# A graph network's attention stage: source and target rows read in place from two and three buffers, no copy of the target rows, another order of steps

## The chip, the cores and the metric

The kernel runs on one core of a Trainium2 chip. The metric is the time of one execution in microseconds (us), as the device counts it; less is better. The engines are PE (matmul; PEld is its weight load), DVE (vector), ACT (scalar), POOL and SP (here both issue DMAs; POOL's are gathers by an index). Each engine works through its own list of instructions in order and waits at semaphores. PE's clock is granted at one of two levels, 1.2 and 2.4 GHz; the views give it as a share of the full one, 0.50 and 1.00.

## The reference

Four graph layers on 100,000 nodes of 128 channels, with 25,000 edges sorted by their target; each is `x = x + layer(relu(layernorm(x)))`. The change lies in the second one, attention with four heads:

```python
proj = (h @ W_lin.T).reshape(N, H, C)          # 4 heads of 32
ps, pd = proj[src], proj[dst]                  # edges, and a loop on every node
z = leaky_relu(ps + pd, 0.2)
logits = einsum('ehc,hc->eh', z, att) + reduced[:, None] * W_eb[:, 0]
e = exp(logits - segment_max(logits, dst)[dst])
attn = e / max(segment_sum(e, dst)[dst], 1e-12)
out = segment_sum(attn * ps, dst) + h @ W_res.T + bias
```

Nodes without an edge only need the loops and are plain matmuls; nodes that are a target or a source need the gathered rows.

## The kernel before, in words

The program has stages A to F, one after the other, with a barrier between. Stage C is the attention over the edges; its code is the block that makes the tiles C_... (from line 1404). It takes the edges in 25 blocks of 1000 (125 partitions x 8), and in every block it also carries one block of 1000 edgeless nodes through all four layers (the "tick", units 0 to 3: layer 3, 2, 1, 0) and the new rows of the targets through layer 2's three products (unit 4).

What one block i does for the edges, by the names of the steps:

- POOL: `find_slots` gathers 8 x 125 slot numbers, `target_rows` gathers the projected target rows into `pv`, `source_rows` the source rows into `pu`. Each is 8 gathers. There is one `pu` and one `pv`. `target_rows`(i) waits until `pv` was copied for i-1, `source_rows`(i) until `values`(i-1) has read `pu`.
- ACT `keep_pv`: copies `pv` into one half of `pv_kept` (two blocks), which the later steps read through `kept_rows`.
- DVE `self` (logits of the loops), `logits` (of the edges); PE and ACT turn them into rows (tl0, tl1, `logit_rows` lr0, lr1); DVE `maxima` (running maxima by target, two scans); PE `turn_maxima` (tm); DVE `exponents`; ACT `exponentials`; DVE `values` (weights times source rows, into V).
- PE `carry`, ACT `keep_carry`, a small DMA of SP (`move_carry`) into V's last row; PE `sums` s0, s1, s2 through one bank, which ACT empties in between (`keep_first`, ks1, ks2); DVE `finish`: the target's new row x2b, from the sums and the kept target row.

What a unit k does: DVE `stats`k, ACT `std`k, DVE `coef`k, ACT `norm`k, PE `turn`k (transposes), ACT `turned`k, PE `mult`k, then DVE `end`k (units 0 to 3) or ACT `second` (unit 4, six copies of its three products, which SP stores in `store_parts`). All multiplies write three banks in turn, two halves per unit (six pieces in `mult4`), so a piece waits until the piece three before it was taken: the second half of `mult2` waits for the first half of `end1`.

The steps of different blocks are interleaved by hand-written numbers, `places`: on each engine the steps of a cycle run in the order of the fractions, and the whole part says how many blocks back a step is. So in cycle n the lists read, with blocks back in brackets:

- POOL: source(2) target(1) slots(0)
- DVE: end2(2) self(0) stats0(1) stats1(1) coef0(1) end3(2) coef1(1) stats2(1) logits(0) coef2(1) finish(1) maxima(0) stats4(1) exponents(0) end0(1) coef4(1) end1(1) values(0)
- ACT: keep_first(2) std1(2) norm0(2) ks1(2) norm1(2) ks2(2) std2(2) second(3) lr0(1) lr1(1) turned0(2) keep_pv(0) norm2(2) turned1(2) norm3(2) std4(2) exponentials(1) turned2(2) norm4(2) keep_carry(1) turned3(2) std0(1) turned4(2)
- PE: turn3(2) turn4(2) s0(1) mult3(2) s1(1) turn0(1) s2(1) mult4(2) tl0(0) tl1(0) mult0(1) turn1(1) turn2(1) tm(0) mult1(1) mult2(1) carry(0)
- SP: store(2) load(1) load_boundaries(0) store_parts(2) store_x2(1) runs.load(0) load_res(0) move_carry(0)

A semaphore that a DMA raises is primed at the stage's start by one small DMA on POOL, which POOL waits for.

Of the kernel before, what the change touches and what calls it, by code (L numbers as in the profile page):

```python
# [114 lines left out]
def gnn_program(nc, x, src_pt, dst_pt, run_last, run_last_before, run_end_before, dst_next_pt, src_row, dst_row, dst_prev_row,  # L115
# [1289 lines left out]
    with ExitStack() as ctx:  # L1405
# [4 lines left out]
        s_x0, s_fin = sem("x_block"), sem("out_stored")  # L1410
        pu, pv = tile("pu", [P, J, C]), tile("pv", [P, J, C])
        pv_kept = tile("pv_kept", [P, 2 * J, C])
        z, zs, zf, mixed = (tile(n, [P, J, C]) for n in ("z", "zs", "zf", "mixed"))
# [18 lines left out]
        s_con, s_con2, s_set = sem("att_loaded"), sem("eb_loaded"), sem("constants_set")  # L1432
        s_pu, s_pv, s_slots = (dma_sem(ctx, "C_" + n) for n in ("src_rows", "dst_rows", "slots_fetched"))
        s_dr, s_rl = sem("equalities_loaded"), sem("res_loaded")
        s_lg, s_ls, s_kept = sem("logits_ready"), sem("self_logits_ready"), sem("pv_kept")
        s_lT, s_lgT, s_G, s_R = sem("logits_turned"), sem("logits_row_ready"), sem("maximum_ready"), sem("maximum_turned")
# [15 lines left out]

        def kept_rows(i):

            return pv_kept[:, bass.ds((i % 2) * J, J), :]

        @block.gpsimd
        def _(pool):
            prime(pool)

            def target_rows(pool, i):

                if i > 0:
                    wait_sw(pool, s_kept, START + i)
                for j in range(J):
                    gather(pv[:, j, :], proj1[:, :], column(slot_d, i, j)).then_inc(s_pv, 16)

            def find_slots(pool, i):

                if i > 0:  # L1470
                    wait_sw(pool, s_slots, FIRST + i * (16 * J))
                for j in range(J):
                    gather(column(slot_s, i, j), slot_of[:, :], column(src_i, i, j)).then_inc(s_slots, 16)

            def source_rows(pool, i):

                if i == EIT - 1:
                    wait_sw(pool, s_slots, FIRST + EIT * (16 * J))
                if i > 0:
                    wait_sw(pool, s_V, START + i)  # L1480
                for j in range(J):
                    gather(pu[:, j, :], proj1[:, :], column(slot_s, i, j)).then_inc(s_pu, 16)
            pipeline(pool, 1, [target_rows, find_slots, source_rows],
                     places=(1.5, 0.83, 2.17))

        @block.sync
        def _(sp):
# [19 lines left out]
            pipeline(sp, st.period, tick.moves() + [runs.load, load_boundaries, load_res, store_x2,  # L1507
                                                    store_parts, runs.move_carry],
                     places=(1.19, 2.06, 0.69, 0.31, 0.81, 1.56, 2.44, 0.94))
            for s_ in (s_fin, s_xst, *s_2st):  # L1510
                sp.wait_ge(s_, START + 32 * EIT)

        @block.vector
        def _(v):
# [13 lines left out]
            def logits(v, i):  # L1528

                step = ch["logits"].start(v, i)  # L1530
                v.wait_ge(s_ls, START + i + 1)
                v.wait_ge(s_pu, FIRST + i * (16 * J) + 16 * J)
                step(DV.tensor_tensor(z[:, :, :], pu[:, :, :], kept_rows(i), ALU.add))
                step(DV.scalar_tensor_tensor(out=z[:, :, :], in0=z[:, :, :], scalar=SLOPE, in1=z[:, :, :],
# [6 lines left out]
            def self_logits(v, i):  # L1541
                step = ch["self"].start(v, i)
                v.wait_ge(s_kept, START + i + 1)
                v.wait_ge(s_arg, START + i)

                step(DV.scalar_tensor_tensor(out=zs[:, :, :], in0=kept_rows(i), scalar=SLOPE, in1=kept_rows(i),
                                             op0=ALU.mult, op1=ALU.max))
# [28 lines left out]
            def values(v, i):  # L1576
                v.wait_ge(s_ex, START + i + 1)
                DV.tensor_tensor(heads(V[:, :, 0:C]), heads(pu[:, :, :]), spread(part(ex, 0)), ALU.mult)
                DV.tensor_copy(V[:, :, C:CH], part(ex, 0))
# [7 lines left out]
            def finish(v, i):  # L1587
# [10 lines left out]
                DV.tensor_tensor(heads(mixed[:, :, :]), heads(runs.total[:, :, 0:C]), spread(gd[:, :, :]), ALU.mult)  # L1598
                step(DV.tensor_tensor(heads(zf[:, :, :]), heads(kept_rows(i)), spread(ed[:, :, :]), ALU.mult))
                v.wait_ge(s_rl, START + i * 32 + 32)  # L1600
# [7 lines left out]
                        values, finish],  # L1608
                     places=(1.25, 1.14, 1.81, 1.36, 1.19, 1.92, 1.53, 1.42, 2.03, 2.31, 1.86, 1.69, 0.08,
                             0.47, 0.64, 0.75, 0.97, 1.58))  # L1610

        @block.scalar
        def _(a):
            def keep_pv(a, i):
                a.wait_ge(s_pv, FIRST + i * (16 * J) + 16 * J)
                a.wait_ge(s_x2, i + (START - 1))
                AC.activation(kept_rows(i), pv[:, :, :], ACT.Copy).then_inc(s_kept, 1)

            def logit_rows(n):
# [17 lines left out]
            def keep_first(a, i):  # L1637
                a.wait_ge(s_x2, START + i)
                runs.keep_sums(0)(a, i)
            pipeline(a, st.period, st.scalar()  # L1640
                     + [second, logit_rows(0), logit_rows(1), keep_pv, exponentials,
                        runs.keep_carry, keep_first,
                        runs.keep_sums(1), runs.keep_sums(2)],
                     places=(2.46, 2.11, 1.93, 2.59, 2.2, 2.07, 2.76, 2.54, 2.28, 2.89, 2.63, 2.98, 2.8, 2.67,
                             3.33, 1.37, 1.41, 0.5, 1.72, 1.85, 2.02, 2.15, 2.24))

        @block.tensor
        def _(pe):
# [18 lines left out]
            def carry(pe, i):  # L1667
# [484 lines left out]
```

## Time and profile before

| | us |
|---|---|
| time before, median of 3 runs | 5819.66 (5803.45 to 5851.82) |
| the profiled execution, its own time | 5825.88 |
| its span, first to last instruction | 5824.2 |
| busy in the span: PE, DVE, ACT, POOL | 4144.5, 3981.1, 3754.8, 3324.5 |
| a cycle of stage C, between the first and the last `values` | 45.65 |

The busy times are of the whole program; stage C is about a fifth of it (from 2228 to some 3455 us of the span). Inside a cycle the rows of a timeline are read by their starts: an instruction that waits shows the idle time before it and what ended it. A busy PE is not PE at its peak, since the ends of its matmuls are modelled.

### The profile page before, as it was taken

Reading aid. Unit: us, or ns where it says so; the run is one execution under the profiler, and the core shown is the slowest. Engines: PE = TensorE matmul, PEld = TensorE weight load, DVE = VectorE, ACT = ScalarE, POOL = GpSimd, SP = SyncE. Lnnn points to the kernel's source line nnn. Section 1 sums busy time; section 2 is a strip of 40 time slices with the busy share of each in tenths; the row PEclk is TensorE's granted clock in tenths of the full one; section 3 lists DMA queues with packets and bytes.
Section 4 is the critical chain, followed back from the end, with each engine's and each line's share of the span. In section 5 each row is a group of like instructions: output and inputs, shape, how many; then the busy total and the mean of one; then the engine's idle time right before and its main releaser. Section 6 shows DMA issues by size and latency. Waiting matters only on the chain. (4 is left out here: it accounts for less than half of the span.)

```text
span 5824.2 us, 89306 instructions
## 1 busy us (share of the span) xinstructions
PE 4144.5 (71%) x25979; PEld 3386.6 (58%) x25979; DVE 3981.1 (68%) x12438; ACT 3754.8 (64%) x9030; POOL 3324.5 (57%) x2432
## 2 busy tenths in 40 slices
PE   2777777678888883777777768888888677743332
PEld 2666656567767672666666657776667566632221
DVE  5888888677777773888888867777777677731111
ACT  2777777679888883667667668888888655520000
POOL 4666666122247715777777715656565445558887
PEclk9888888789998996787888879999999877765555
DMA  5777777246568763444444435555555599943332
GB/s 129 211 200 211 206 206 199 78 125 170 160 166 158 162 162 80 102 122 111 108 113 113 121 97 119 128 127 122 118 124 139 119 250 243 244 118 81 80 81 73
DMA packets 710696, 826.75 MB, mean 142 GB/s; under 512 B 215187, under 2 KB 551261, under 8 KB 710212
## 3 DMA queue, kind: packets, MB, share of 16 engines
q1 hardware_dynamic: 478706, 707.58, 44.8%
q0 software_dynamic: 231008, 113.34, 11.3%
q8 instruction: 214, 3.51, 0.3%
q14 instruction: 270, 2.21, 0.1%
q10 hardware_dynamic: 498, 0.11, 0.0%
HBM read 450.88 MB, written 371.83 MB: 141 GB/s over the span
## 5 line engine op out<-in xcount | busy, mean ns | idle before, releaser
L1741 POOL DMA_INDIRECT back_sums<-D_bs,D_idx x200 | 414.7, 2074 | 208.7 <-issue 99.7
L711 POOL DMA_INDIRECT slot_of<-slot_v,once_i x200 | 257.4, 1287 | 424.1 <-DMA slot_of<-slot_v,once_i 363.1
L509 ACT ACTIVATE D_h<-xl,D_off,D_sm 125x128 f32<-125x128 f32 x1200 | 476.8, 482 | 13.5 <-DVE D_off L491 11.8
L711 POOL DMA_INDIRECT out<-E_x4S,E_outs x200 | 287.8, 1439 | 252.7 <-DVE E_x4S L2002 154.7
L706 POOL DMA_INDIRECT D_fu<-fwd,slot_s x200 | 260.3, 1301 | 279.7 <-PE D_T L837 208.4
L803 PE MATMUL F_carry<-F_pu,run_ends 125*9 125x129 f32 x400 | 88.8, 415 | 390.6 <-DMA F_pu<-proj,slot_s 390.6
L2076 DVE TENSOR_SCALAR F_rc<-F_run_total 125x8 f32<-125x8 f32 x25 | 5.8, 233 | 512.9 <-ACT F_run_total L846 512.9
L706 POOL DMA_INDIRECT slot_s<-slot_of,src_i x200 | 320.6, 1603 | 61.9 <-issue 60.7
L509 ACT ACTIVATE A_h<-A_xg,shift,scale 125x128 f32<-125x128 f32 x800 | 318.1, 482 | 58.0 <-PE A_gram L521 34.1
L706 POOL DMA_INDIRECT C_pu<-proj,slot_s x200 | 250.7, 1254 | 178.7 <-DVE C_run_kept L1585 124.7
L706 POOL DMA_INDIRECT A_xv<-x,dst_i x200 | 243.8, 1219 | 167.2 <-issue 163.0
L706 POOL DMA_INDIRECT A_xu<-x,src_i x200 | 250.0, 1250 | 151.0 <-DVE A_a0S L1045 94.3
L527 PE MATMUL D_tp<-ident,D_h 125*128 125x125 f32 x1600 | 248.3, 286 | 118.6 <-ACT D_h L509 118.6
L711 POOL DMA_INDIRECT slot_of<-slot_e,lead_i x200 | 265.2, 1326 | 99.1 <-issue 95.4
L809 ACT ACTIVATE F_run_kept<-F_carry 9x129 f32<-9x129 f32 x25 | 6.7, 269 | 481.8 <-PE F_carry L804 481.8
L527 PE MATMUL C_tp<-ident,C_h 125*128 125x125 f32 x1000 | 167.3, 315 | 190.6 <-ACT C_hT L541 127.0
L706 POOL DMA_INDIRECT C_pv<-proj,slot_d x200 | 265.7, 1328 | 61.0 <-issue 61.0
L803 PEld LDWEIGHTS F_carry<-F_pu,run_ends 125*9 125x9 f32 x400 | 51.3, 133 | 424.2 <-DMA F_pu<-proj,slot_s 358.5
L706 POOL DMA_INDIRECT F_pu<-proj,slot_s x200 | 254.4, 1272 | 61.9 <-issue 57.3
L527 PE MATMUL B_tp<-ident,B_h 125*128 125x125 f32 x1400 | 193.2, 278 | 120.1 <-ACT B_hT L541 95.3
L711 POOL DMA_INDIRECT out<-F_outb,lead_i x200 | 239.6, 1198 | 68.3 <-issue 64.2
L527 PEld LDWEIGHTS D_tp<-ident,D_h 125*128 125x128 f32 x1600 | 186.7, 147 | 155.9 <-ACT D_h L509 132.7
(436 smaller groups left out, 14439.5 us busy)
## 6 DMA issues: line engine op xcount, KB each, us to landing
A_xg<-x SPq DMA_DIRECT2D x100, 448.0 KB
back_sums<-A_zero SPq DMA_DIRECT2D x50, 451.5 KB
D_x<-x SPq DMA_DIRECT2D x50, 448.0 KB
out<-D_final SPq DMA_DIRECT2D x50, 448.0 KB
A_drow<-dst_row SPq DMA_DIRECT2D x25, 492.2 KB
A_srow<-src_row SPq DMA_DIRECT2D x25, 488.3 KB
D_srow<-src_row SPq DMA_DIRECT2D x25, 488.3 KB
E_backD<-back_sums SPq DMA_DIRECT2D x25, 451.5 KB
```

Of the source, the lines that this page charges most:

```text
L509: ins = AC.activation(h[:, j, 0:C], self.u[k].x[:, j, :], ACT.Relu, scale=scale[:, j:j + 1], bias=shift[:, j:j + 1])
L527: ins = PE_.transpose(self.tp[half][:, j * P:(j + 1) * P], h[:, half * HALF + j, 0:C], ident[0:P, 0:P])
L706: return GP.indirect_dma_start(out=to, out_offset=None, in_=table, in_offset=bass.IndirectOffsetOnAxis(ap=index, axis=0))
L711: return GP.indirect_dma_start(out=table, out_offset=bass.IndirectOffsetOnAxis(ap=index, axis=0), in_=of, in_offset=None, bounds_check=lim ...
L803: PE_.matmul(out_, ends[:, j * R:(j + 1) * R], self.values(i)[0:P, j, :], start=j == 0, stop=False)
L809: AC.activation(self.kept[:, :], self.carry_bank[0:R, :], ACT.Copy).then_inc(self.s_kept, 1)
L1741: GP.indirect_dma_start(out=back[:, :], in_=bs[:, n, :], in_offset=None, compute_op=ALU.add, out_offset=bass.IndirectOffsetOnAxis(ap=colum ...
L2076: step(DV.tensor_scalar(rc8[:, :], runs.total[:, :, C], 1.0, None, ALU.max))
```

## The change

`pu` becomes two tiles and `pv` three, each with a semaphore of its own; block i uses `pu[i % 2]` and `pv[i % 3]`. The copy `keep_pv`, the tile `pv_kept` and `kept_rows` go, and `self`, `logits` and `finish` read `pv[i % 3]`. `target_rows`(i) waits for `finish`(i-3), `source_rows`(i) for `values`(i-2); `self` and `logits` wait for the gathers' DMAs. All `places` are new. Nothing else is changed: every other instruction is the same.

```diff
-        pu, pv = tile("pu", [P, J, C]), tile("pv", [P, J, C])
-        pv_kept = tile("pv_kept", [P, 2 * J, C])
+        pu, pv = ([tile(f"{n}{k}", [P, J, C]) for k in range(r)] for n, r in (("pu", 2), ("pv", 3)))
...
-                if i > 0:
-                    wait_sw(pool, s_kept, START + i)
+                if i >= 3:
+                    wait_sw(pool, s_x2, START + i - 2)
                 for j in range(J):
-                    gather(pv[:, j, :], proj1[:, :], column(slot_d, i, j)).then_inc(s_pv, 16)
+                    gather(pv[i % 3][:, j, :], proj1[:, :], column(slot_d, i, j)).then_inc(s_pv[i % 3], 16)
...
-                if i > 0:
-                    wait_sw(pool, s_V, START + i)
+                if i >= 2:
+                    wait_sw(pool, s_V, START + i - 1)
                 for j in range(J):
-                    gather(pu[:, j, :], proj1[:, :], column(slot_s, i, j)).then_inc(s_pu, 16)
+                    gather(pu[i % 2][:, j, :], proj1[:, :], column(slot_s, i, j)).then_inc(s_pu[i % 2], 16)
             pipeline(pool, 1, [target_rows, find_slots, source_rows],
-                     places=(1.5, 0.83, 2.17))
+                     places=(1.17, 0.5, 1.83))
...
-                v.wait_ge(s_pu, FIRST + i * (16 * J) + 16 * J)
-                step(DV.tensor_tensor(z[:, :, :], pu[:, :, :], kept_rows(i), ALU.add))
+                v.wait_ge(s_pu[i % 2], FIRST + (i // 2 + 1) * (16 * J))
+                step(DV.tensor_tensor(z[:, :, :], pu[i % 2][:, :, :], pv[i % 3][:, :, :], ALU.add))
...
-                v.wait_ge(s_kept, START + i + 1)
+                v.wait_ge(s_pv[i % 3], FIRST + (i // 3 + 1) * (16 * J))
...
-            def keep_pv(a, i):
-                a.wait_ge(s_pv, FIRST + i * (16 * J) + 16 * J)
-                a.wait_ge(s_x2, i + (START - 1))
-                AC.activation(kept_rows(i), pv[:, :, :], ACT.Copy).then_inc(s_kept, 1)
```

The new `places` give these lists in cycle n (blocks back in brackets):

- POOL: target(1) slots(0) source(1)
- DVE: coef4(2) end1(2) end2(2) exponents(1) stats0(1) self(0) values(1) coef0(1) end3(2) stats1(1) stats2(1) coef1(1) coef2(1) logits(0) finish(1) end0(1) stats4(1) maxima(0)
- ACT: std4(2) turned2(2) norm4(2) turned3(2) exponentials(1) std0(1) turned4(2) keep_carry(1) norm0(1) keep_first(1) std1(1) std2(1) ks1(1) second(2) ks2(1) turned0(1) norm1(1) norm2(1) lr0(0) turned1(1) lr1(0) norm3(1)
- PE: mult3(2) carry(1) s0(1) turn0(1) s1(1) mult4(2) s2(1) turn1(1) tl0(0) mult0(1) tl1(0) turn2(1) mult1(1) mult2(1) tm(0) turn3(1) turn4(1)
- SP: load(2) load_res(1) runs.load(1) load_boundaries(0) store_parts(3) store_x2(2) move_carry(1) store(2)

## Rows read from the trace of the kernel before

**Rows 1.** Tile C_V, all of it: xcount: min/median/max ns, first and last start us.

```profile
L1578 DVE TENSOR_TENSOR C_V<-C_pu,C_ex x25: 1212/1215/1224, 2306.4 to 3402.1; 125x1024 f32<-125x1024 f32 x25
```

**Rows 2.** Timeline of POOL: start us, length us, operation, [idle before, releaser].

```profile
2724.22 1.20 POOL L706 DMA_INDIRECT C_pu<-proj,slot_s  x1 [4.03 <-DVE C_run_kept L1585]
...
2737.10 1.21 POOL L706 DMA_INDIRECT C_pv<-proj,slot_d  x1 [0.30 <-issue]
...
2769.26 1.20 POOL L706 DMA_INDIRECT C_pu<-proj,slot_s  x1 [3.72 <-DVE C_run_kept L1585]
```

**Rows 3.** Timeline of ACT in the same cycle.

```profile
2754.14 1.06 ACT L1617 ACTIVATE C_pv_kept<-C_pv 125x1024 f32<-125x1024 f32 x1 [3.13 <-DMA C_pv<-proj,slot_d]
...
2755.11 3.17 ACT L509 ACTIVATE C_h<-xl,C_off,C_sm 125x128 f32<-125x128 f32 x8
...
2758.18 1.03 ACT L541 ACTIVATE C_hT<-C_tp 128x500 f32<-128x500 f32 x2
```

**Rows 4.** Timeline of DVE, one cycle: each step's first instruction.

```profile
2726.98 1.22 DVE L1546 SCALAR_TENSOR_TENSOR C_zs<-C_pv_kept 125x1024 f32<-125x1024 f32 x1
...
2730.85 1.64 DVE L463 BATCH_NORM_STATS2 C_st<-xl 125x6 f32<-125x128 f32 x8
...
2733.11 1.64 DVE L463 BATCH_NORM_STATS2 C_st<-xl 125x6 f32<-125x128 f32 x8
...
2740.73 1.22 DVE L1533 TENSOR_TENSOR C_z<-C_pu,C_pv_kept 125x1024 f32<-125x1024 f32 x1
...
2746.29 0.18 DVE L1592 TENSOR_TENSOR C_den<-C_run_total,C_ex 125x32 f32<-125x32 f32 x1
...
2752.46 2.28 DVE L1558 TENSOR_TENSOR_SCAN C_F<-C_apart,C_f_last,C_lgT 4x1000 f32<-4x1000 f32 x1
...
2757.42 1.72 DVE L463 BATCH_NORM_STATS2 C_st<-C_x2b 125x6 f32<-125x128 f32 x8
...
2762.58 0.19 DVE L1570 TENSOR_TENSOR C_mf<-C_R,C_ls 125x32 f32<-125x32 f32 x1 [2.74 <-PE C_R L1665]
...
2763.18 1.28 DVE L670 TENSOR_TENSOR C_final<-C_mm,xl 125x512 f32<-125x512 f32 x2
...
2766.79 1.22 DVE L1578 TENSOR_TENSOR C_V<-C_pu,C_ex 125x1024 f32<-125x1024 f32 x1
...
2768.09 0.27 DVE L1585 TENSOR_TENSOR C_run_kept<-C_run_kept,C_ex 9x128 f32<-9x128 f32 x1
```

**Rows 5.** Timeline of PE at both levels of its clock.

```profile
2713.32 1.90 PE L527 MATMUL C_tp<-ident,C_h 125*128 125x125 f32 x8 [3.79 <-ACT C_hT L541]
...
2717.33 3.78 PE L559 MATMUL C_mm<-W_self,C_hT 128*125 128x128 f32 x16
...
2721.04 0.68 PE L556 MATMUL C_mm<-bias_l,ones 3*125 3x512 bf16 x1
...
2726.27 3.21 PE L803 MATMUL C_R<-C_V,run_ends 125*9 125x132 f32 x16
...
2733.01 0.94 PE L837 MATMUL C_T<-C_V,C_run_S 126*125 126x132 f32 x6 [0.78 <-DMA C_V<-C_run_kept]
...
2733.88 0.42 PE L556 MATMUL C_mm<-bias_bn,ones 3*125 3x512 bf16 x1
...
2736.63 0.84 PE L837 MATMUL C_T<-C_V,C_run_S 126*125 126x132 f32 x6
...
2788.30 1.04 PE L559 MATMUL C_mm<-W_self,C_hT 128*125 128x128 f32 x8
...
2790.92 0.59 PE L1656 MATMUL C_L<-ident,C_lg 125*4 125x125 f32 x4
```

**Rows 6.** Windows: length, busy of PE PEld DVE ACT POOL, granted clock, DMA, GB/s.

```profile
2713.30:2728.40 15.10, 15.09 (x62) 12.41 (x63) 8.57 (x26) 9.33 (x22) 9.25 (x8) 0.50 0.19 39
2729.00:2746.00 17.00, 12.94 (x100) 10.68 (x98) 16.38 (x53) 13.19 (x32) 13.65 (x12) 1.00 0.39 105
...
2783.50:2786.50 3.00, 3.00 (x17) 3.00 (x15) 2.17 (x3) 3.00 (x9) 2.39 (x3) 0.50 0.19 44
```

More of the change, by code:

```diff
@@ L1432, in gnn_program @@
         s_con, s_con2, s_set = sem("att_loaded"), sem("eb_loaded"), sem("constants_set")
-        s_pu, s_pv, s_slots = (dma_sem(ctx, "C_" + n) for n in ("src_rows", "dst_rows", "slots_fetched"))
+        s_slots = dma_sem(ctx, "C_slots_fetched")
+        s_pu, s_pv = ([dma_sem(ctx, f"C_{n}{k}") for k in range(r)] for n, r in (("src_rows", 2), ("dst_rows", 3)))
         s_dr, s_rl = sem("equalities_loaded"), sem("res_loaded")
-        s_lg, s_ls, s_kept = sem("logits_ready"), sem("self_logits_ready"), sem("pv_kept")
+        s_lg, s_ls = sem("logits_ready"), sem("self_logits_ready")
         s_lT, s_lgT, s_G, s_R = sem("logits_turned"), sem("logits_row_ready"), sem("maximum_ready"), sem("maximum_turned")
@@ L1451, in gnn_program @@
         block = ctx.enter_context(nc.Block())
-        def kept_rows(i):
-            return pv_kept[:, bass.ds((i % 2) * J, J), :]
         @block.gpsimd
@@ L1508, in _ @@
                                                     store_parts, runs.move_carry],
-                     places=(1.19, 2.06, 0.69, 0.31, 0.81, 1.56, 2.44, 0.94))
+                     places=(2.06, 2.94, 1.31, 0.44, 1.19, 2.69, 3.56, 1.81))
             for s_ in (s_fin, s_xst, *s_2st):
@@ L1542, in self_logits @@
                 step = ch["self"].start(v, i)
-                v.wait_ge(s_kept, START + i + 1)
+                v.wait_ge(s_pv[i % 3], FIRST + (i // 3 + 1) * (16 * J))
                 v.wait_ge(s_arg, START + i)
-                step(DV.scalar_tensor_tensor(out=zs[:, :, :], in0=kept_rows(i), scalar=SLOPE, in1=kept_rows(i),
+                step(DV.scalar_tensor_tensor(out=zs[:, :, :], in0=pv[i % 3][:, :, :], scalar=SLOPE, in1=pv[i % 3][:, :, :],
                                              op0=ALU.mult, op1=ALU.max))
@@ L1577, in values @@
                 v.wait_ge(s_ex, START + i + 1)
-                DV.tensor_tensor(heads(V[:, :, 0:C]), heads(pu[:, :, :]), spread(part(ex, 0)), ALU.mult)
+                DV.tensor_tensor(heads(V[:, :, 0:C]), heads(pu[i % 2][:, :, :]), spread(part(ex, 0)), ALU.mult)
                 DV.tensor_copy(V[:, :, C:CH], part(ex, 0))
@@ L1598, in finish @@
                 DV.tensor_tensor(heads(mixed[:, :, :]), heads(runs.total[:, :, 0:C]), spread(gd[:, :, :]), ALU.mult)
-                step(DV.tensor_tensor(heads(zf[:, :, :]), heads(kept_rows(i)), spread(ed[:, :, :]), ALU.mult))
+                step(DV.tensor_tensor(heads(zf[:, :, :]), heads(pv[i % 3][:, :, :]), spread(ed[:, :, :]), ALU.mult))
                 v.wait_ge(s_rl, START + i * 32 + 32)
@@ L1608, in _ @@
                         values, finish],
-                     places=(1.25, 1.14, 1.81, 1.36, 1.19, 1.92, 1.53, 1.42, 2.03, 2.31, 1.86, 1.69, 0.08,
-                             0.47, 0.64, 0.75, 0.97, 1.58))
+                     places=(1.42, 1.25, 1.86, 1.64, 1.53, 2.08, 1.69, 1.58, 2.14, 2.47, 2.03, 1.92, 0.31,
+                             0.75, 0.97, 1.19, 1.36, 1.81))
         @block.scalar
         def _(a):
-            def keep_pv(a, i):
-                a.wait_ge(s_pv, FIRST + i * (16 * J) + 16 * J)
-                a.wait_ge(s_x2, i + (START - 1))
-                AC.activation(kept_rows(i), pv[:, :, :], ACT.Copy).then_inc(s_kept, 1)
             def logit_rows(n):
@@ L1640, in _ @@
             pipeline(a, st.period, st.scalar()
-                     + [second, logit_rows(0), logit_rows(1), keep_pv, exponentials,
+                     + [second, logit_rows(0), logit_rows(1), exponentials,
                         runs.keep_carry, keep_first,
                         runs.keep_sums(1), runs.keep_sums(2)],
-                     places=(2.46, 2.11, 1.93, 2.59, 2.2, 2.07, 2.76, 2.54, 2.28, 2.89, 2.63, 2.98, 2.8, 2.67,
-                             3.33, 1.37, 1.41, 0.5, 1.72, 1.85, 2.02, 2.15, 2.24))
+                     places=(1.7, 1.39, 1.25, 1.89, 1.75, 1.48, 2.07, 1.8, 1.52, 2.16, 1.98, 2.3, 2.11, 2.02,
+                             2.61, 0.84, 0.93, 1.2, 1.34, 1.43, 1.57, 1.66))
         @block.tensor
@@ L1672, in _ @@
                         runs.sums(1), runs.sums(2)],
-                     places=(1.62, 1.32, 1.85, 1.68, 1.91, 1.74, 2.21, 2.03, 2.44, 2.09, 0.5, 0.56, 0.79, 0.97,
+                     places=(1.56, 1.21, 1.74, 1.44, 1.79, 1.68, 2.03, 1.91, 2.32, 1.97, 0.5, 0.62, 0.85, 1.09,
                              1.15, 1.26, 1.38))
```

## The prediction

> **What bounds the kernel now.** I read the views in this order: the page's engine shares, the tile V of the attention stage for the length of a cycle, and then one cycle on each engine's timeline. The engine shares say little, for no engine is near full over the span. The stage's own pace says more: the first instruction of `values` starts 25 times between 2306.4 and 3402.1, so 24 cycles take 1095.7 us, 45.65 us each [rows 1]. Only these cycles are changed.
>
> What closes the cycle is a chain through POOL, and it is read backwards from POOL's own wait. POOL's eight source gathers wait 3.72 to 4.03 us for the last instruction of `values` [rows 2]. From 2724.22 they take 12.88 us to the first target gather at 2737.10; the eight target gathers and their landing last until the copy on ACT at 2754.14, 17.04 us, of which ACT stood 3.13 us waiting for that landing [rows 2, 3]. The copy takes 0.97 to the next start, `norm2` 3.07, and from 2758.18 to 2762.58 PE and ACT turn its rows and PE turns the maxima; DVE waits 2.74 of that at `exponents` [rows 3, 4]. `exponents`, three short steps and `values` end at 2768.36 and POOL goes on at 2769.26. 12.88 + 17.04 + 0.97 + 3.07 + 4.40 + 5.78 + 0.90 = 45.04, the whole cycle. POOL without its wait is 41.32 us, and DVE's steps, added up below, are 39.1.
>
> **What the change removes.** The copy `keep_pv` (1.06 us of ACT, and ACT's wait of 3.13 before it [rows 3]) goes. With two source buffers the gathers of block i wait for `values` of i-2, with three target buffers for `finish` of i-3: both a whole cycle earlier than needed, so the chain above is cut at both places. `self` and `logits` now wait for the gathers themselves; POOL runs ahead of them by its spare time, so I cost that at nothing as long as the cycle is longer than POOL's 41.32, and at the difference if it is not. What the copy's landing wait held up on ACT (`norm2`, then PE's turn) is no longer late for that reason. By this part alone the cycle would fall to POOL's 41.32, a gain of 24 x 4.3 = 104 us.
>
> **What the new order puts in its place.** The orders are lists that engines follow without overtaking, so a loop through them sets the cycle. I walk it from the end of `values`(n-1), taken as 0.
>
> First A, to the end of `ks2`. PE does `carry`, then s0, turn0, s1, all of `mult4`, and s2; ACT does `ks2` behind `second`, which follows `mult4`. `carry` took 3.5 at the granted clock 0.50 (3.21 and its last pair) and s0 started 3.24 us after it, being behind a copy on ACT and the small DMA of the carry [rows 5]. PE has nothing to do in that gap now, because in the new order nothing stands between `carry` and s0. For the level of the clock I take one ratio: a multiply with bias took 5.23 at 0.50 (2721.04 to 2726.27) and 2.75 at 1.00 (2733.88 to 2736.63), 1.90 times [rows 5]. s0 0.87, turn0 1.0 (1.90 low), s1 0.84 make 2.7, or 5.15 low. `mult4` is two times 2.62 = 5.24 (2788.30 to 2790.92) [rows 5], low 10.0. s2 and `ks2` I put at 1.0, by s1 and a short copy. A = 0.1 + 1.85 + 3.24 + 2.7 + 5.24 + 1.0 = 14.1 at the full clock, and 0.1 + 3.5 + 3.24 + 5.15 + 5.24 + 1.0 = 18.2 if everything up to `mult4` is low. In this time DVE has `coef0`, `end3`, `stats1`, `stats2`, two `coef`s and `logits`: 2733.11 to 2740.73 and on to 2746.29, 13.2 us [rows 4]. In the old order `self` and `stats0` and `end2` stood there as well, some 7.4 us more. So `finish` waits at DVE, 0.9 to 5 us, with everything behind it in DVE's list.
>
> Then B, to the end of `end0`. DVE has `finish`, 6.17 [rows 4], but `end0` needs `mult0`, which PE does only after turn1 and the first turn of the logits, and turn1 follows `turned0` (1.03) and `norm1` (3.07) [rows 3], which ACT begins only after `ks2`. B = 1.03 + 3.07 + 0.5 + 0.59 + 2.75 + 0.64 (half of 1.28 [rows 4]) = 8.6; with PE low it is 1.03 + 3.07 + 0.95 + 1.1 + 5.23 + 0.64 = 12.0. Either is more than 6.17.
>
> C is DVE alone: `stats4` 2.26, `maxima` 4.96, `exponents` 0.60, `stats0` 2.26, `self` 3.87, `values` 1.57, together 15.5 [rows 4]. X lies within it, from `maxima` to `exponents`: the second half of `mult2` writes the bank of the first half of `end1`, which stands behind `maxima` and `coef4`, and the maxima are turned only after it. With 0.4 for `coef4` and 0.14 for the hand-over, X = 0.4 + 0.64 + 1.37 + 1.1 + 0.14 = 3.65, low 0.4 + 0.64 + 2.6 + 2.1 + 0.14 = 5.9; the 2.1 is the gap between the ends of the turn at 2713.32 and the multiply at 2717.33 [rows 5].
>
> At the full clock the cycle is 14.1 + 8.6 + 15.5 + 3.65 = 41.85. DVE's work in it is 13.2 + 6.17 + 1.28 + 15.5 + 0.4 + 2 x 1.28 = 39.1.
>
> **Which level of the clock.** After PE stood idle for 3.79 us [rows 5] the clock was granted at 0.50 for 15.1 us, though PE was counted busy for 15.09 of them; then it was at 1.00 for 17 us with PE busy for 12.94 [rows 6]. A 3 us stretch at 0.50 stood at the start of `mult4` at 2783.50 as well, again behind a gap, and the level came back during it [rows 6]. The new order has such gaps at three places of the loop: before `carry` (PE has done `mult3` and waits for `values`), between `carry` and s0 (3.24), and between s2 and turn1 (`turned0` and half of `norm1`, 1.03 + 1.5 = 2.6, with little work behind). In the old order the multiplies stood in these places, and its low stretches fell beside POOL's long chain, where they cost little. So I take A low up to `mult4` and `mult4` at the full clock, 18.2; B in the middle of its bounds, 10.3; X a third of the way up, 4.4, since `mult1` works without a break just ahead of it.
>
> The Trainium skill's page "TensorE: Matmul & The Clock Gate", section "Loop structure matters more than you think", says the same in a sentence: "Whether your matmuls stay warm is determined by **your loop nest**". The windows agree with it in that the level follows what PE did before [rows 6], and by it the new order, with more gaps, gets the higher sum.
>
> The cycle is 18.2 + 10.3 + 15.5 + 4.4 = 48.4 us, 2.75 more than 45.65, and 24 of them make +66 us. At the edges of the stage three more semaphores are primed on POOL before the first gather, each with a small DMA and a wait for its landing; the nearest rows are a gather's issue of 1.20 [rows 2] and ACT's wait of 3.13 for a landing [rows 3], so 13 us at most; against it the last `second` stands one cycle earlier in ACT's list. I set these against each other, with 13 us either way for the range. The profiled execution took 5825.88, 6.2 above the median of the three runs, so the sum 5825.88 + 66 = 5892 stands for a median of 5886.
>
> SP's list: the carry's DMA stands last but one, behind `store_x2` and the stores of `second` from an earlier block, which wait for work a cycle old; they go out behind the boundaries' load, after `maxima`, and are issued well before the next carry. I cost it at nothing; if one of them were late, s0 would wait with it.
>
> **The rivals.** (1) It is faster: the clock stays at 1.00 through the loop and the cut of POOL's chain shows. Its place is PE's gap between `carry` and s0; its price is the difference between 41.85 and 45.65, -91 us, 5728. It decides from the point where what the low level adds to A, B and X stays under 1.4 us a cycle (43.2). The Trainium skill, "Trainium Kernel Development and Optimization", section "Best Practices", speaks for it: double-buffer, to overlap DMA with compute. The trace bears out that POOL's wait exists [rows 2]; against it stands that every long gap of PE here was followed by the low level. 0.12. (2) No change: only A is low, B and X at 1.00: 18.2 + 8.6 + 15.5 + 3.65 = 45.95, +7 us, 5827. This is the old cycle again with another owner. 0.28. (3) Forecast, 0.52. (4) Deeper: `mult4` loses 1.5 us in its first 3 as well, B and X wholly low: 19.7 + 12.0 + 15.5 + 5.9 = 53.1, +179, near 6000. 0.08. That the change would not cut the chain I exclude: the waits it writes lie two and three blocks back.
>
> **Range and chances.** 1% is 58 us, about what a measurement of this kernel can tell from no change; it corresponds to cycles of 43.2 and 48.1. Faster takes (1), within 1% takes (2), slower takes (3) and (4). For 8 in 10 I leave out (1) and the far end of (4): from 5790 (cycle 44.4) to 5960 (51.5).
>
> **What the profile would show.** Right: POOL's wait moves and grows to about 7 us; the copy's rows are gone; DVE waits at the first instruction of `finish` for ACT's `run_total`, and at `end0` for PE; `values` to `values` near 48; granted clock at 0.50 in the stretch from `carry` to `mult4`. Wrong: the clock near 1.00 there, no wait at `finish`, cycles near 42 with POOL never waiting; or DVE waiting for a gather's landing at `self` or `logits`, which would mean that POOL is the bound.

## The result and the profile after

| | before | after |
|---|---|---|
| median, runs of the comparison | 5820.65 (4 runs) | 5904.0 (4 runs, 5894.13 to 5916.71) |
| ratio, 95% interval | | 1.0138 (1.0099 to 1.0177) |
| the profiled execution, its own time | 5825.88 | 5916.71 |
| its span | 5824.2 | 5915.0 |
| a cycle of stage C | 45.65 | 49.02 |

The change makes the kernel slower by 1.4%. I read the profile after in the order of the prediction. First the tile V of the attention stage, which answers to [rows 1]:

```profile
L1574 DVE TENSOR_TENSOR C_V<-C_pu,C_ex x25: 1217/1219/1240, 2316.3 to 3492.7; 125x1024 f32<-125x1024 f32 x25
```

(3492.7 - 2316.3) / 24 = 49.02 us: each cycle is 3.37 us longer, 24 of them 81 us, and the span grew by 90.8. The rest lies at the edges. From the first prime to the first gather POOL took 14.90 us (2227.96 to 2242.86) where it took 9.69 before, so the three more primes cost 5.2 us; from the first gather to the first `values` it took 4.8 more, so that the first `values` came 9.9 later; from the last `values` to the first prime of stage D it was 53.5 instead of 57.3, 3.8 less. Stage D so began 86.8 us later.

Next, which waits there are in ten cycles (2700 to 3180): engine, line, what was waited for, us in total, times, the longest.

```profile
POOL C_pv L706 <- DVE C_x2b L1601: 91.2, 9, 14.6
...
DVE C_final L670 <- PE C_mm L559: 37.6, 18, 2.4
DVE C_den L1588 <- ACT C_run_total L846: 20.4, 10, 2.9
...
DVE C_sm L489 <- ACT C_sm L478: 17.1, 8, 4.5
...
DVE C_mf L1566 <- PE C_R L1656: 15.7, 10, 1.6
```

POOL, which closed the old cycle, now waits some 10 us in a cycle for `finish` (C_x2b) in this stretch, and 151.6 us in all from 2400 to 3300, some 8 in a cycle, so it no longer sets the pace. Three waits of DVE repeat in every cycle, and they are the seams of the loop that the prediction walked: `finish` (C_den) waits for `ks2`, `end0` (C_final) for `mult0`, twice, and `exponents` (C_mf) for the turned maxima. The wait for C_sm, `coef1`'s for ACT, stands in 8 of the cycles; it lies inside A, and DVE waits for `ks2` behind it all the same.

One cycle, on PE's timeline; it begins where `values` ends:

```profile
2711.06 2.07 PE L559 MATMUL C_mm<-W_bn,C_hT 128*125 128x128 f32 x8
2713.06 3.69 PE L803 MATMUL C_R<-C_V,run_ends 125*9 125x132 f32 x16
...
2720.31 1.69 PE L837 MATMUL C_T<-C_V,C_run_S 126*125 126x132 f32 x6 [3.24 <-DMA C_V<-C_run_kept]
2721.79 1.87 PE L527 MATMUL C_tp<-ident,C_h 125*128 125x125 f32 x8
...
2724.19 1.04 PE L559 MATMUL C_mm<-W_self,C_hT 128*125 128x128 f32 x8
...
2729.43 0.61 PE L837 MATMUL C_T<-C_V,C_run_S 126*125 126x132 f32 x4
2733.04 0.65 PE L527 MATMUL C_tp<-ident,C_h 125*128 125x125 f32 x4 [2.99 <-ACT C_h L509]
...
2739.65 2.07 PE L559 MATMUL C_mm<-W_r,C_hT 128*125 128x128 f32 x8
...
2750.71 0.51 PE L556 MATMUL C_mm<-bias_l,ones 3*125 3x512 bf16 x1 [2.26 <-DVE xl L666]
```

and the same cycle on DVE's:

```profile
2712.36 0.27 DVE L1581 TENSOR_TENSOR C_run_kept<-C_run_kept,C_ex 9x128 f32<-9x128 f32 x1
...
2730.54 0.19 DVE L1588 TENSOR_TENSOR C_den<-C_run_total,C_ex 125x32 f32<-125x32 f32 x1 [1.77 <-ACT C_run_total L846]
...
2741.76 0.69 DVE L670 TENSOR_TENSOR C_final<-C_mm,xl 125x512 f32<-125x512 f32 x1 [1.85 <-PE C_mm L559]
...
2749.45 0.21 DVE L1558 TENSOR_SCALAR C_f_diag<-ident,C_f_diff 4x4 f32<-4x4 f32 x1
...
2755.55 0.19 DVE L1566 TENSOR_TENSOR C_mf<-C_R,C_ls 125x32 f32<-125x32 f32 x1 [1.59 <-PE C_R L1656]
...
2763.56 0.27 DVE L1581 TENSOR_TENSOR C_run_kept<-C_run_kept,C_ex 9x128 f32<-9x128 f32 x1
```

The reader can lay the prediction's terms on these rows. `values` ends at 2712.63 and `ks2` with the start of `finish`, 2730.5: A = 17.9. `end0` ends at 2742.45: B = 11.9. DVE then works without a wait to the end of `maxima`; from there, 2749.6, to `exponents`, 2755.55, is X = 6.0. The rest of the 51.2 us, 7.1 and 8.3, is DVE at work. In this cycle PE stands idle longest in three places, 3.24 us behind `carry`, 2.99 before turn1, 2.26 between the halves of `mult2`, and what follows each is slow: the row of 8 multiplications takes 2.07 at 2739.65 where `mult4`'s takes 1.04. Windows of the same cycle (length; busy PE, PEld, DVE, ACT, POOL; granted clock; DMA; GB/s):

```profile
2712.70:2717.10 4.40, 4.38 (x21) 2.26 (x19) 4.30 (x14) 0.00 (x0) 3.49 (x4) 0.54 0.09 15
2717.10:2724.10 7.00, 3.79 (x20) 3.79 (x21) 3.86 (x21) 4.22 (x12) 5.78 (x5) 0.76 0.67 181
2724.10:2729.40 5.30, 5.30 (x51) 5.30 (x50) 4.53 (x6) 3.49 (x6) 1.34 (x2) 1.00 0.20 46
2733.00:2742.00 9.00, 8.08 (x33) 5.84 (x34) 4.67 (x6) 5.98 (x15) 3.60 (x3) 0.54 0.45 118
...
2750.70:2755.50 4.80, 4.79 (x20) 4.21 (x21) 1.85 (x3) 2.48 (x7) 3.89 (x4) 0.52 0.87 228
```

In this cycle the clock is near 0.50 in `carry`, in `mult0` and in the turned maxima, and full in `mult4`. Not every cycle is like it. Of the 19 cycles that the table of terms below averages, 11 have `carry` at a granted clock of 0.51 to 0.71, and their A is 16.5 to 20.6. In the other 8 the clock in `carry` is 1.00 and A is 14.9. In those 8, and in one of the 11, PE stood idle 1.8 to 2.3 us just ahead of `carry`; one of the 8, on PE's timeline:

```profile
2813.68 1.97 PE L803 MATMUL C_R<-C_V,run_ends 125*9 125x132 f32 x16 [1.92 <-DVE C_run_kept L1581]
```

Over 900 us of the stage, before and then after:

```profile
2400.00:3300.00 900.00, 685.48 (x4168) 567.00 (x4167) 750.62 (x1954) 610.29 (x1374) 667.52 (x474) 0.81 0.44 114
```

```profile
2400.00:3300.00 900.00, 711.61 (x3816) 587.24 (x3815) 693.12 (x1809) 550.72 (x1253) 616.09 (x451) 0.73 0.43 107
```

PE is counted busy for longer with 8% fewer rows of multiplications (7% fewer blocks fit into the stretch): the mean clock fell from 0.81 to 0.73.

### The profile page after: what moved, and what is told of

Same layout as the page of the kernel before. It is cut to its first block and busy times, and to the rows that moved or that the text cites. A ratio compares the mean times of both kernels' runs of the same rounds, so it can differ in the third digit from the quotient of the medians.

```text
span 5915.0 us, 89255 instructions
## 1 busy us (share of the span) xinstructions
PE 4251.9 (72%) x25979; PEld 3474.4 (59%) x25979; DVE 3987.9 (67%) x12438; ACT 3736.6 (63%) x9005; POOL 3299.4 (56%) x2435
## 5 line engine op out<-in xcount | busy, mean ns | idle before, releaser
L706 POOL DMA_INDIRECT C_pv<-proj,slot_d x200 | 285.9, 1429 | 221.5 <-DVE C_x2b L1601 166.3
L706 POOL DMA_INDIRECT slot_s<-slot_of,src_i x200 | 275.0, 1375 | 62.1 <-issue 60.7
L527 PE MATMUL C_tp<-ident,C_h 125*128 125x125 f32 x1000 | 225.4, 397 | 96.8 <-ACT C_h L509 96.4
```

What stands on the lines that cost most here:

```text
L527: ins = PE_.transpose(self.tp[half][:, j * P:(j + 1) * P], h[:, half * HALF + j, 0:C], ident[0:P, 0:P])
L706: return GP.indirect_dma_start(out=to, out_offset=None, in_=table, in_offset=bass.IndirectOffsetOnAxis(ap=index, axis=0))
```

## The experiments

The theory that went into them: the buffers do what was predicted and free POOL's chain; the new order then closes another cycle, the loop A, B, C, X, and PE's low clock behind its gaps makes that loop longer than the old one. The rivals: the new order is slow for its dependences alone, whatever the clock; or POOL still holds the pace, by its gathers or by what they cost DVE; or the buffers bring nothing.

All nine runs, with the kernel before on the same chip each time. It took 5818.0 to 5830.1 us there, so a difference between the medians of two rows is uncertain by some 10 us, and the ratios, with their intervals, stand beside it where it matters. "Clock" is the granted clock from 2400 to 3300 us, "cycle" comes from the first and the last `values`.

| kernel | median, us | ratio to before (95%) | cycle | clock |
|---|---|---|---|---|
| the change | 5904.0 | 1.0138 (1.0099 to 1.0177) | 49.02 | 0.73 |
| e1 buffers, old order | 5761.1 | 0.9869 (0.9835 to 0.9904) | 42.48 | 0.82 |
| e2 the change, 22 idle multiplications | 5829.2 | 0.9993 (0.9973 to 1.0014) | 45.21 | 0.86 |
| e3 the change, s2 ahead of `mult4` | 5973.8 | 1.0229 (1.0191 to 1.0266) | 50.98 | 0.70 |
| e4 the change, 38 idle multiplications | 5769.9 | 0.9933 (0.9904 to 0.9963) | 43.37 | 0.92 |
| e5 the change, `mult0` ahead of turn1 | 5806.8 | 0.9980 (0.9960 to 1.0001) | 44.25 | 0.80 |
| e6 e1, 6 of 8 target gathers | 5728.7 | 0.9863 (0.9811 to 0.9914) | 41.66 | 0.84 |
| e7 e5 and 34 idle multiplications | 5732.1 | 0.9857 (0.9818 to 0.9896) | 41.58 | 0.97 |
| e8 e1, 8 idle multiplications | 5745.4 | 0.9860 (0.9829 to 0.9892) | 42.26 | 0.85 |
| e9 the change, 6 of 8 target gathers | 5909.1 | 1.0128 (1.0090 to 1.0165) | 48.75 | 0.74 |

The loop's terms, read from the timelines as above and averaged over 19 cycles (C, DVE's own work, is 15.5 in all; A ends with `ks2` also where DVE begins `finish` later):

| | A | B | X | sum with C |
|---|---|---|---|---|
| predicted | 18.2 | 10.3 | 4.4 | 48.4 |
| the change | 16.41 | 11.87 | 5.34 | 49.1 |
| e2 | 14.85 | 11.05 | 3.83 | 45.2 |
| e3 | 12.22 | 17.40 | 6.03 | 51.2 |
| e4 | 14.78 | 8.71 | 4.12 | 43.1 |
| e5 | 16.95 | 7.57 | 4.18 | 44.2 |
| e7 | 13.44 | 7.84 | 4.47 | 41.3 |

**e1: one part alone.** The buffers and their waits as in the change, the steps in the order of the kernel before (without the copy):

```diff
             pipeline(pool, 1, [target_rows, find_slots, source_rows],
-                     places=(1.17, 0.5, 1.83))
+                     places=(1.5, 0.83, 2.17))
...
-                     places=(1.56, 1.21, 1.74, 1.44, 1.79, 1.68, 2.03, 1.91, 2.32, 1.97, 0.5, 0.62, 0.85, 1.09,
+                     places=(1.62, 1.32, 1.85, 1.68, 1.91, 1.74, 2.21, 2.03, 2.44, 2.09, 0.5, 0.56, 0.79, 0.97,
```

and so the lists of DVE, ACT and SP.

> The changed kernel's buffers and waits, with the places of the kernel before on every engine (the copy's place left out). Theory: the buffers cut the chain through POOL and cost nothing, the new order alone is what loses; so the cycle falls below 45.65, to between POOL's 41.3 and some 44 (PE's gap ahead of turn2 shrinks, exponents still waits 1 to 3 us), 5730 to 5780 us. Rival 1, contention of the gathers or of reading the rows in place: near the changed kernel, 5880 to 5920. Rival 2, another owner of the old cycle (PE's turns at the low clock): 5800 to 5840.

It took 5761.1 us, ratio 0.9869. Its tile V:

```profile
L1574 DVE TENSOR_TENSOR C_V<-C_pu,C_ex x25: 1212/1215/1230, 2314.3 to 3333.7; 125x1024 f32<-125x1024 f32 x25
```

and its POOL, grouped by operation over 2400 to 3300 (count, busy us, mean ns, idle before and its releasers):

```profile
L706 POOL DMA_INDIRECT slot_s<-slot_of,src_i x162 | 280.9, 1734 | 49.4 <-issue 46.0 <-DVE C_x2b L1601 3.4
L706 POOL DMA_INDIRECT C_pu<-proj,slot_s x176 | 234.3, 1331 | 53.6 <-issue 53.6
L706 POOL DMA_INDIRECT C_pv<-proj,slot_d x168 | 213.2, 1269 | 51.2 <-issue 51.2
```

POOL's idle time is issue but for 3.4 us, so it runs without a break and is the bound, as the prediction said of the buffers alone. The two parts of the change go opposite ways: the buffers take 69 us off, the new order puts 143 back on by the medians (5904.0 against 5761.1) and 157 by the ratios (1.0138 against 0.9869) and by the cycles ((49.02 - 42.48) x 24). That the buffers bring nothing is refuted.

**e2: the clock alone.** The order of the change, with multiplications of the identity, whose product nobody reads, where PE stands idle: 8 behind `carry`, 8 behind s2, 6 between the halves of `mult2`. They wait until the bank that they write is empty, and add nothing to any result.

```diff
+            def fill(bank, n):
+                for _ in range(n):
+                    PE_.matmul(bank[:, 0:128], ident[:, :], ident[:, :], start=True, stop=True)
...
             def carry(pe, i):
                 pe.wait_ge(s_V, START + i + 1)
                 runs.carry(pe, i)
+                pe.wait_ge(runs.s_total, START + i * runs.n)
+                fill(t_bank, 8)
+
+            def last_sums(pe, i):
+                runs.sums(2)(pe, i)
+                pe.wait_ge(s_lgT, START + 2 * i + 2)
+                fill(l_bank, 8)
+
+            def between(pe, i):
+                pe.wait_ge(s_lgT, START + min(2 * i + 4, 2 * EIT))
+                fill(l_bank, 6)
...
```

> The changed kernel with extra matmuls, whose result nobody reads, in the three places where its list leaves PE idle: 8 after carry, 8 after s2, 6 between the halves of mult2. Nothing else is changed. Theory: the low clock costs some 6 us of the 49.0 us cycle, so with the gaps filled the granted clock in the stage rises from 0.73 to over 0.9, A falls to 14 to 15, B to 9, X to 4, and the cycle to 42 to 44: 5730 to 5790 us. Rival, the order itself sets 49 and the low clock is only where PE waits anyway: the clock rises and the time stays at 5890 to 5920, or grows by the extra work.

5829.2 us: 75 us less than the change (84 by the ratios), by work that is added and not needed. So order alone is not the reason. But the cycle of 45.21 missed the expected 42 to 44. Its window from 2400 to 3300

```profile
2400.00:3300.00 900.00, 750.28 (x5044) 627.86 (x5044) 757.09 (x1967) 598.35 (x1369) 702.41 (x492) 0.86 0.46 115
```

and one `carry` on PE's timeline say why:

```profile
2820.72 3.69 PE L805 MATMUL C_R<-C_V,run_ends 125*9 125x132 f32 x16 [3.19 <-DVE C_run_kept L1583]
```

I had left a gap unfilled, the one ahead of `carry`. The change has it in 9 of the 19 cycles, at 1.8 to 2.3 us; here it is 3.19 us in nearly every cycle, and `carry` takes 3.69 behind it, the same as at the low clock above. `mult0` stayed low too (B is 11.05).

**e4: more of the same.** 10 ahead of `carry`, 8 behind it, 14 behind s2, 6 in `mult2` (the lines that differ from e2's, whose wait behind `carry` goes):

```diff
             def carry(pe, i):
+                pe.wait_ge(runs.s_total, START + i * runs.n)
+                fill(t_bank, 10)
                 pe.wait_ge(s_V, START + i + 1)
...
-                fill(l_bank, 8)
+                fill(l_bank, 14)
```

> The changed kernel with more of the extra matmuls: 10 ahead of carry, 8 after it, 14 after s2, 6 between the halves of mult2. With 8, 8 and 6 the cycle fell from 49.0 to 45.2, with carry (3.19 us idle ahead of it) and mult0 still at the low clock. Theory: those two now run at the full clock too, A 14.1, B 9, X 3.8, cycle 42 to 43.5, 5745 to 5790 us, clock in the stage over 0.92. Rival, the extra work itself takes up what the clock gives: 45 to 47, 5820 to 5870.

The window of this kernel over the same 900 us:

```profile
2400.00:3300.00 900.00, 807.21 (x5946) 709.38 (x5945) 794.52 (x2068) 625.86 (x1431) 712.30 (x511) 0.92 0.48 122
```

5769.9 us, a cycle of 43.37, the clock at 0.92. The terms are close to the prediction's sums for the full clock (14.1, 8.6, 3.65): 14.78, 8.71, 4.12. So filling the gaps gives back 5.65 of the new order's 6.54 us over e1, with the same steps in the same order.

The 14.78 is a mean of two kinds of cycle. In 13 of the 19, A is 13.3 to 13.6, and these cycles take 41.8 us in the mean, which is the prediction's sum for the full clock, 41.85. In the other 6, A is 17.4 to 18.4 and the cycle 45.7 to 46.8. In the one shown here `mult3` is still at the low clock, the ten idle multiplications (two records each) begin only as `values` ends, and `carry` waits behind them; in all six it begins 4.1 to 4.6 us behind `values`:

```profile
2765.87 4.23 PE L1662 MATMUL C_T<-ident 128*128 128x128 f32 x20
2770.03 1.97 PE L805 MATMUL C_R<-C_V,run_ends 125*9 125x132 f32 x16
```

So the rival of this run, that the extra work takes up what the clock gives, holds in a third of the cycles.

**e3: a change of order that should have helped.** s2 and `ks2` ahead of `mult4` and `second`, so that `finish` need not wait for them:

```diff
                              2.61, 0.84, 0.93, 1.2, 1.34, 1.43, 1.57, 1.66))
+                             2.61, 0.84, 0.93, 1.2, 1.34, 1.43, 1.57, 1.59))
...
-                             1.15, 1.26, 1.38))
+                             1.15, 1.26, 1.3))
```

> The changed kernel with s2 ahead of mult4 on PE and ks2 ahead of second on ACT; all else in its place. Theory (a loop through the lists): finish no longer waits for ks2 (its 2 us a cycle go), but norm1 still follows second, so mult0 and end0 come as late as before and the wait moves to end0: cycle 48.5 to 49.5, 5885 to 5915 us. Rival, the wait at finish is what the cycle pays: 2 us or more less, 5840 to 5860.

5973.8 us, slower still, beyond what I expected. DVE's waits in its ten cycles from 2700 to 3180:

```profile
DVE C_final L670 <- PE C_mm L559: 74.8, 20, 5.8
DVE C_mf L1566 <- PE C_R L1656: 14.4, 9, 1.6
```

The wait at `finish` is gone and A fell by 4.2, but `end0` waits twice as long as in the change and B rose by 5.5: `mult4` now stands between `ks2` and `turned0`, in the part of the loop that `finish` used to hide. (DVE's own steps hold `finish` back to 14.5 us behind `values` there, so 2.3 of that B are DVE at work.) The direction was right (the wait moves to `end0`). My number was not. The clock fell as well, to 0.70: `carry` is at 0.53 to 0.65 in every cycle from 2400 to 3400, where the change has it full in 8 of 19. How much of the miss that makes, and why the clock fell, I did not test.

**e5: the step that hurts most, moved.** In PE's list the first turn of the logits and `mult0` go ahead of turn1, which waits for `norm1`:

```diff
-                     places=(1.56, 1.21, 1.74, 1.44, 1.79, 1.68, 2.03, 1.91, 2.32, 1.97, 0.5, 0.62, 0.85, 1.09,
+                     places=(1.42, 1.21, 1.74, 1.44, 1.79, 1.68, 2.03, 1.91, 2.32, 1.97, 0.4, 0.62, 0.85, 1.09,
```

> The changed kernel with tl0 and mult0 ahead of turn1 on PE, no other edit. Theory (end0 waits for mult0, and mult0 waits only because turn1 stands ahead of it): B falls from 11.9 to what finish and end0 take, 7.5; mult0 runs close behind mult4 at the full clock; cycle 44.7 to 46.5, 5800 to 5850 us, the wait at end0 under 1 us. Rival, a loop elsewhere (norm1, norm2, the logits' rows, maxima) sets the same pace: the wait goes on to maxima and the cycle stays at 48 to 49, 5880 to 5910.

The longest waits of DVE in this kernel, 2700 to 3180:

```profile
DVE C_den L1588 <- ACT C_run_total L846: 25.4, 11, 2.6
DVE C_sm L489 <- ACT C_sm L478: 16.6, 11, 2.3
DVE C_mf L1566 <- PE C_R L1656: 10.4, 11, 1.6
```

5806.8 us, a cycle of 44.25. No row of `end0` (C_final) is left among the waits; B is 7.57 instead of 11.87, `finish` by itself being 6.17 [rows 4]. Two numbers in the list of places are worth 97 us (92 by the ratios), at a clock of only 0.80. So the reason has two halves that overlap: B is long because `mult0` stands behind turn1, and longer because PE does both at the low clock.

**e7: both.** e5's order, with 10 ahead of `carry`, 8 behind it, 10 behind turn1, 6 in `mult2` (what e4 has as well is left out):

```diff
+            def after_turn(pe, i):
+                pe.wait_ge(runs.s_total, START + (i + 1) * runs.n)
+                fill(t_bank, 10)
...
+                             1.15, 1.26, 1.38, 1.46))
```

> The changed kernel with tl0 and mult0 ahead of turn1, and extra matmuls ahead of carry (10), after carry (8), after turn1 (10) and between the halves of mult2 (6). Theory: A 14.1, B 7.5, X 3.8, so 41 to 42.5 with POOL's 41.3 to 42.5 as the floor: 5720 to 5765 us. Rival, the two edits remove the same time: no better than the better of the two alone, 5790 or more.

The window of this kernel, 2400 to 3300:

```profile
2400.00:3300.00 900.00, 789.78 (x6055) 683.75 (x6055) 826.84 (x2160) 654.72 (x1498) 716.45 (x503) 0.97 0.49 125
```

and its POOL by operation in that stretch:

```profile
L708 POOL DMA_INDIRECT C_pu<-proj,slot_s x175 | 253.4, 1448 | 53.4 <-issue 53.4
L708 POOL DMA_INDIRECT slot_s<-slot_of,src_i x160 | 244.1, 1526 | 48.8 <-issue 46.6 <-DVE C_x2b L1603 2.1
L708 POOL DMA_INDIRECT C_pv<-proj,slot_d x168 | 218.9, 1303 | 51.2 <-issue 51.2
```

5732.1 us and a cycle of 41.58, faster than both kernels of the study, and by its ratio not to be told from e1. POOL's idle time is issue again but for 2.1 us: with the loop out of the way the new order, too, ends at POOL, close to the prediction's 41.32.

**e6 and e9: is POOL the bound?** Both orders with 6 of the 8 gathers of the target rows in each block. The other two tiles stay zero, so a quarter of the target rows is left out of the sums.

```diff
-                for j in range(J):
+                for j in range(FETCHED):
                     gather(pv[i % 3][:, j, :], proj1[:, :], column(slot_d, i, j)).then_inc(s_pv[i % 3], 16)
...
-                v.wait_ge(s_pv[i % 3], FIRST + (i // 3 + 1) * (16 * J))
+                v.wait_ge(s_pv[i % 3], FIRST + (i // 3 + 1) * (16 * FETCHED))
```

> The changed buffers with the old order, and only 6 of each block's 8 gathers of target rows (the rows of the other two tiles are left at zero, so part of the target rows is not computed rightly). POOL's work falls by 2 x 1.5 us a cycle. Theory: with the old order POOL itself bounds the stage, so its cycle of 42.5 falls by 1.5 to 3 us to the next bound (DVE's 39.1 and its waits): 5690 to 5735 us. Rival, PE or DVE bounds it already: 5750 to 5765.

> The changed kernel with 6 of the 8 gathers of the target rows (the other two tiles are zero throughout, so that the output is not the reference's). Theory (the changed kernel's cycle is closed by the loop through carry, sums and unit 0, and POOL only waits): POOL's wait for finish grows from 9 to some 12 us, the cycle stays at 48.5 to 49.5 us and the time at 5890 to 5915. Rival (POOL's gathers still hold the cycle, by the port they share with DVE or by the DMA engines): the cycle falls by the 2.5 to 3 us of the two gathers and the time to 5820 to 5850.

In e6, the old order, the ratio of 0.9863 can't be told from e1's 0.9869 by their intervals. The time of 5728.7 lies inside the window expected, but the cycle fell by 0.82, some 20 us in all and not the 1.5 to 3 a cycle expected. POOL now waits (its waits, 2700 to 3180):

```profile
POOL C_pv L706 <- DVE C_x2b L1604: 50.0, 10, 7.4
```

So POOL, which had no such wait in e1, was the bound there, with another one less than a microsecond behind it, which I have not traced. In e9, the new order, two gathers fewer change nothing (48.75 against 49.02; 5909.1 us), and POOL's waits take them up. In the same view:

```profile
POOL C_pv L706 <- DVE C_x2b L1604: 98.1, 10, 11.9
POOL C_pu L706 <- DVE C_run_kept L1584: 30.1, 10, 4.1
```

The wait for `finish` stayed near 10 us, and a new one of 3.0 for `values` stands beside it; the theory had put all 12 at `finish`. That POOL's gathers hold the changed kernel's pace is refuted.

**e8: the clock where POOL is the bound.** e1 with 8 idle multiplications between s1 and turn0, where PE waits longest for ACT:

```diff
+            def before_turn(pe, i):
+                pe.wait_ge(s_lgT, START + 2 * i + 2)
+                for _ in range(8):
+                    PE_.matmul(l_bank[:, 0:128], ident[:, :], ident[:, :], start=True, stop=True)
...
-                             1.15, 1.26, 1.38))
+                             1.15, 1.26, 1.38, 1.29))
```

> The new buffers with the old places (5761 us, a cycle of 42.5 us, granted clock 0.82 in 2400:3300), plus 8 idle 128x128 fp32 matmuls between s1 and the unit-0 transposes, where PE waits some 2.6 us a cycle for ACT and after which the clock is 0.50 for part of the cycle. Theory (with the buffers POOL's gathers close the cycle, so a faster PE is worth nothing there): the clock rises to 0.87 or more, the cycle stays within 42.0 to 42.7 us and the time at 5750 to 5775. Rival (the low clock costs the old order as much as it costs the new one): the cycle falls to 41.5 or less and the time to 5715 to 5740.

Its tile V:

```profile
L1574 DVE TENSOR_TENSOR C_V<-C_pu,C_ex x25: 1207/1215/1226, 2306.4 to 3320.6; 125x1024 f32<-125x1024 f32 x25
```

The cycle is 42.26 (e1: 42.48), inside what the theory gave, and the rival's 41.5 is not reached. The time of 5745.4 is 5 us under the theory's window, but the ratio, 0.9860, is that of e1 within its interval. But the clock rose only to 0.85, not to 0.87, so this is a weak dose, and it shows only that a little more clock is worth little here.

## Why the prediction was right, step by step

The direction, the mechanism and the total held: 5886 predicted, 5904.0 measured. Three terms were off: A was 1.8 too high, B 1.6 and X 0.9 too low, so that the sum came out 0.7 below the measured one. That it came so near is luck in part, for the size of no term but C was right.

- **The chain through POOL is cut** (a gain of 24 x 4.3 = 104 us by the buffers alone, at a floor of 41.32). Right in kind: e1 shows POOL without a wait and no other gain or loss in its place. In size, the cycle fell by 3.17, 76 us, and the time by 69, since POOL's own cycle was 42.48 there: its gathers took 1.27 to 1.73 us in the mean, and the 41.32 was reached only in e7 (41.58).
- **A, 18.2.** Measured 16.41. I took everything up to `mult4` at the low clock. The windows show 0.54 in `carry` and 0.76 from there to `mult4`; s0, turn0 and s1 took 3.88 in the cycle shown, between the bounds of 2.7 and 5.15. `mult4` was at the full clock, 5.24. The gap behind `carry` is 3.24 in the cycle shown, the very number taken from [rows 5], but that is chance: over the 19 cycles of the table it runs from 2.2 to 4.6, 2.6 in the mean. The step that was wrong is the gap ahead of `carry`, behind which I charged the low clock. In the cycle shown it is not there: `mult3` was itself at the low clock and ended only as `carry` began. Where it is there, in 9 of 19 cycles, `carry` ran at the full clock in 8 of them, A was 14.9, and these cycles pull the mean to 16.41; in the other 11 A was 17.6 in the mean, near the 18.2 that I took. So "every long gap of PE here was followed by the low level", which I held against rival (1), does not hold for this gap of the new kernel. The 3.5 for a slow `carry` was too little as well: the row that I read it from [rows 5] runs on past 2728.4, where the window at 0.50 ends [rows 6], and here it took 4.0, from 2713.06 to its last pair's end.
- **B, 10.3, the middle of 8.6 and 12.0.** Measured 11.87, the bound for the low clock: the window from 2733 to 2742 gives 0.54, behind the idle 2.99 before turn1. Here the middle was the wrong choice. I had named that gap as one of three and then counted half of what it does.
- **X, 4.4.** Measured 5.34, and 6.0 in the cycle shown, against a low bound of 5.9. The reason I gave, that `mult1` works without a break just ahead, failed: PE stood 2.26 between the halves of `mult2`, since the second half waits for `end1`, as the prediction's own walk of X has it.
- **C, 15.5**, read from the rows of before, was 15.5. The sum, 48.4, was measured as 49.1.
- **The edges, set at zero** within 13 us either way: the primes cost 5.2, the last part of the stage gave 3.8 back, and the first block took 4.8 more. The stage D began 86.8 us later where the cycles account for 81, so they come to 6.
- **POOL's wait grows to about 7 us:** it is some 8 from 2400 to 3300, and some 10 (91.2 in 9) in the stretch shown. The copy is gone, DVE waits at `finish` and `end0`, and no `self` or `logits` waits for a gather, as said.
- **The clock.** The Trainium skill, "TensorE: Matmul & The Clock Gate", section "Loop structure matters more than you think", makes the nest of loops decide whether multiplications run fast; the prediction let that choose the higher sum. The runs agree in that what stands in the loop sets the level: with the kernel's steps in the same order and PE's gaps filled, 0.73 became 0.92 and 49.02 became 43.37 (e4).
- **The rivals.** (1), the full clock, would have given a cycle of 41.85; e4, which comes near that clock, has 43.37 in the mean and 41.8 in the 13 cycles in which the idle multiplications hold nothing up, so its price was right and only its condition is not met. (2) and (4) have cycles of 45.95 and 53.1; the measured 49.02 lies where the forecast put it.

What is open: what decides in which cycles `carry` keeps the full clock, what stands next behind POOL in the old order at 41.66, and why e3's clock fell. No run shortened the way from `carry` to s0, 2.2 us at the least; the idle multiplications only fill it.

## What to carry to other kernels

Take a cut wait and a new order apart before you judge them: here one was worth -69 us and the other +143 to +157, and together they looked like a double buffer that doesn't help. Once a long wait is gone, walk the loop that is left through every in-order list, count the gaps of PE in it, and read from the rows which level of the clock follows each, before you charge it. In this kernel the work behind the 3.0 us ahead of turn1 was slow in every cycle of the table (B 11.5 to 11.9, so the mean of the two levels was the wrong charge), while `carry` was mostly at the full clock behind its 1.8 to 2.3. A step that waits for nothing late (`mult0`) does not belong behind one that does (turn1): that single move was worth 97 us by the medians (92 by the ratios), and idle multiplications in the gaps 134 (119).

## What the runs showed of the hardware that was not expected

- **Work that nobody needs made the kernel faster.** e4 ran 56% more multiplications in the same 900 us (5946 against 3816 records, of which a part is that more blocks fit) and was 134 us shorter by the medians, 119 by the ratios, as the granted clock went from 0.73 to 0.92.
- **A gap moves.** Filling three of PE's gaps (e2) widened a fourth, the one ahead of `carry`, to 3.19 us in nearly every cycle. The slow kernel has it in 9 of 19 cycles, at 1.8 to 2.3 us, and `carry` was at the full clock behind it in 8 of these; behind the 3.19 shown it took 3.69, as at the low clock.
- **A filler can stand in the way.** In 6 of 19 cycles of e4 the ten idle multiplications meant for the gap ahead of `carry` came late and held it up by some 4 us.
- **A gather's issue on POOL is not a constant.** On POOL's timeline after the change, in the cycle shown, seven of the eight source gathers took 1.20 to 1.24 us; of the target gathers two were far longer:

```profile
2711.34 2.02 POOL L706 DMA_INDIRECT slot_s<-slot_of,src_i  x1 [0.30 <-issue]
...
2743.74 1.20 POOL L706 DMA_INDIRECT C_pv<-proj,slot_d  x1 [0.30 <-issue]
2745.25 2.67 POOL L706 DMA_INDIRECT C_pv<-proj,slot_d  x1 [0.31 <-issue]
2748.22 1.97 POOL L706 DMA_INDIRECT C_pv<-proj,slot_d  x1 [0.30 <-issue]
2750.49 1.20 POOL L706 DMA_INDIRECT C_pv<-proj,slot_d  x1 [0.30 <-issue]
```

The two long ones began while DVE ran the two scans of `maxima` (from 2744.61 to 2749.17). In the kernel before, from 2400 to 3300, all 40 gathers that a scan overlaps took 1.95 to 3.10 us, and the other 442 have a median of 1.20. The scans are not all of it: the slot gather at 2711.34 took 2.02 beside `values`. No run took the scans away, so that they are the cause is argued, not shown. The means in e1 (1734 ns for the slot numbers, 1269 for the target rows) suggest that what a gather costs depends on what stands beside it, and with it the floor that POOL sets: 42.48 in one order, 41.58 in another.
